# A DLRM tower on one core: Grams in eight pieces, ten tables by matmul, gathers paced over three buffers

### What is the reference?

```python
e = stack([tbl_f[ids[:, f]] for f in range(26)], axis=1)       # 2048 x 26 x 128
combined = concatenate([dense[:, None, :], e], axis=1)          # 27 vectors a sample
interactions = einsum('bfd,bgd->bfg', combined, combined)       # the Gram
z = concatenate([dense, interactions[:, TRIU_I, TRIU_J], dense], axis=1)
h = maximum(z @ W_top1 + b_top1, 0); h = maximum(h @ W_top2 + b_top2, 0)
y = h @ W_top3
```

### Which lines change?

- Ten tables are looked up (seven of 1000 rows, three of 1250, smallest first) and sixteen gathered. A pair has 86 chunks.
- `marks` is a ring of 28 chunks in which the halves lie one behind the other. VectorE marks the first seven halves of the next pair (`AHEAD`, four for pair 1) before the second Gram's layout; a half waits for the last one that used its chunks.
- The ids for the marks are 16-bit integers (before 32-bit), loaded in one DMA a pair after pair 0.
- A Gram has eight parts of 32 matmuls. Between any two stand transposes or one to three of the four products of a layer part, by the order in `even_gram` and `odd_gram`. In pair 0, where there is no layer yet, the first Gram has the transposes of tile 1 between, the second nothing. The last Gram stands in one piece but for `pair_rows`.
- The transposes of tiles 0, 2 and 4 come after the third group of look-ups of their own pair (`EARLY`); those of the later even tiles stay in the Gram before.
- `emb` has three buffers. A gather waits for the point of TensorE's order that lies 0.7 pair before its own share of the pair (`pace`, `places_of`, `PACE_LEAD`), the points being weighted with lengths written in the code.
- `pair_dots` and `y_sb` have one buffer; the dense features have four pairs' room and are loaded for two pairs at once.
- At the start the first id columns are loaded before the first table, the dense features and two weights before the last table, and VectorE splits the first table before it waits for the row numbers. TensorE waits for the identity only before its first transposes.

```diff
-LOOKED_UP = 11
+LOOKED_UP = 10
-SLOTS = 2
+SLOTS = 3
+EARLY = 3
+PACE_LEAD = 0.7
+PIECES = 8
-MARK_SLOTS = 4
+MARK_CHUNKS = 28
...
-    small = by_size[LOOKED_UP - 1::-1]
+    small = by_size[:LOOKED_UP]
...
+    HALVES = 2 * LOOKED_UP
+    SIZES = [n // 2 for n in N_CHUNKS for _ in range(2)]
+    MARKS_AT = []
+    for size in SIZES:
+        at = MARKS_AT[-1] + SIZES[len(MARKS_AT) - 1] if MARKS_AT else 0
+        MARKS_AT.append(at if at + size <= MARK_CHUNKS else 0)
...
+    AHEAD = max(h for h in range(1, HALVES + 1) if sum(SIZES[:h]) <= MARK_CHUNKS)
...
-        id_cols = sb("id_cols", [P, LOOKED_UP, 2 * P], i32)
-        marks = sb("marks", [P, MARK_SLOTS, HALF_CHUNKS, 2 * P], fp32r)
+        id_cols = sb("id_cols", [P, LOOKED_UP, 2 * P], mybir.dt.int16)
+        marks = sb("marks", [P, MARK_CHUNKS, 2 * P], fp32r)
...
         def pace(t, n):
...
+            due = (GATHERED * t + n) / (2 * GATHERED) - PACE_LEAD
+            behind = [place[1:] for place in reached if place[0] <= due]
+            return behind[-1] if behind else None
...
-                for n in range(QUAD // 4 * part, QUAD // 4 * (part + 1)):
+                for n in range(QUAD // PIECES * part, QUAD // PIECES * (part + 1)):
...
+            def even_gram(i):
+                layer(i - 1, 0)
+                gram(2 * i, 0)
+                flip(2 * i + 1, 0)
+                layer(i - 1, 1, range(0, 1))
+                gram(2 * i, 1)
+                layer(i - 1, 1, range(1, 3))
+                gram(2 * i, 2)
+                flip(2 * i + 1, 1)
+                layer(i - 1, 1, range(3, 4))
+                gram(2 * i, 3)
+                layer(i - 1, 2, range(0, 2))
+                gram(2 * i, 4)
...
+                layer(i - 1, 3, range(1, 2))
+                gram(2 * i, 7)
+                layer(i - 1, 3, range(2, 4))
...
+            def odd_gram(i):
+                layer(i - 1, 4, range(0, 2))
+                gram(2 * i + 1, 0)
+                next_flip(0)
+                layer(i - 1, 4, range(2, 3))
+                gram(2 * i + 1, 1)
+                pair_rows(2 * i)
...
+                third_layer(i - 1, range(0, 1))
+                gram(2 * i + 1, 6)
+                next_flip(3)
+                gram(2 * i + 1, 7)
+                third_layer(i - 1, range(1, 2))
...
+            lay_out(0)
+            for i in range(1, pairs):
+                lay_out(2 * i - 1)
+                for h in range(4 if i == 1 else AHEAD, HALVES):
+                    mark(i, h)
                 lay_out(2 * i)
                 if i + 1 < pairs:
-                    mark_table(i + 1, 0)
-                    mark_table(i + 1, 1)
+                    for h in range(AHEAD):
+                        mark(i + 1, h)
             lay_out(tiles - 1)
```

More of the change, by code:

```diff
@@ L149, in tower @@
         s_act = sem("mlp_activations")
-        s_out = [sem(f"out_stored_{b}") for b in range(2)]
+        s_out = sem("out_stored")
         block = ctx.enter_context(nc.Block())
@@ new lines, in tower @@
+        reached = []
+        for i in range(pairs):
+            spent, whole_pair = 0, sum(place[2] for place in places_of(i))
+            for signal, value, length in places_of(i):
+                spent += length
+                reached.append((i + spent / whole_pair, signal, value))
+        def pace(t, n):
+            due = (GATHERED * t + n) / (2 * GATHERED) - PACE_LEAD
+            behind = [place[1:] for place in reached if place[0] <= due]
+            return behind[-1] if behind else None
@@ new lines, in _ @@
+            pe.wait_ge(s_zeroed, 1)
+            last = pairs - 1
+            for i in range(pairs):
+                looking_up(i, range(LOOK_FIRST))
+                if i == 0:
+                    pe.wait_ge(s_ident, 16)
+                if i < EARLY:
+                    for k in range(GROUPS):
+                        flip(2 * i, k)
+                looking_up(i, range(LOOK_FIRST, LOOK_GROUPS))
+                if i == 0:
+                    for part in range(0, PIECES, 2):
+                        grams(0, part)
+                    for part in range(PIECES):
+                        gram(1, part)
+                    pair_rows(0)
+                    continue
+                if i == 1:
+                    pe.wait_ge(s_weights, 16 * 5)
+                    pe.wait_ge(s_w1d, 1)
+                even_gram(i)
+                if i < last:
+                    odd_gram(i)
@@ L440, in _ @@
+            for part in range(PIECES):
+                gram(tiles - 1, part)
+                if part == 3:
+                    pair_rows(tiles - 2)
+            layer(last - 1, 4)
+            layer(last - 1, 5)
             pair_rows(tiles - 1)
             third_layer(last - 1)
-            first_layer(last)
-            second_layer(last)
+            for q in range(H1C + H2C):
+                layer(last, q)
             third_layer(last)
```

351 lines of the change are left out of this document (181 added, 170 removed).

### What does the profiler show before the change?

The page is one execution under the profiler, slowest core; times in us unless marked ns, Lnnn a source line. Parts: engine busy times, 40 slices in busy tenths (PEclk is TensorE's granted clock), DMA queues, the critical chain, the costliest instruction groups (busy, mean ns, idle before and its releaser), DMA issues.

```text
span 435.3 us, 14355 instructions
## 1 busy us (share of the span) xinstructions
PE 388.4 (89%) x6336; PEld 340.2 (78%) x6336; DVE 276.7 (64%) x829; ACT 142.9 (33%) x204; POOL 260.2 (60%) x244
## 2 busy tenths in 40 slices
PE   0965857999999989999979999999899999899998
PEld 0854745977789877998859887898679988899776
DVE  4997808993739924794719927596439927496220
ACT  3535222323333333223332243333332343243322
POOL 6774777776576544788766546658567987700000
PEclk9996977999999999999998999999999999999999
DMA  7945362333213321233223322133122222200000
GB/s 268 414 130 160 106 240 58 93 110 87 57 46 97 85 76 44 55 93 94 67 54 87 90 69 62 48 90 115 40 56 56 92 75 69 59 7 2 5 3 0
DMA packets 15903, 37.65 MB, mean 86 GB/s; under 512 B 5349, under 2 KB 7149, under 8 KB 15842
## 3 DMA queue, kind: packets, MB, share of 16 engines
q1 hardware_dynamic: 8162, 20.99, 14.1%
q0 software_dynamic: 7680, 15.74, 13.9%
HBM read 36.71 MB, written 0.01 MB: 84 GB/s over the span
## 4 chain that ended last, share of the span: by engine, by line
PE 67%; DVE 23%; issue 6%; DMA 2%; ACT 1%; SPq 0%; DVEq 0%
PE flip_ps L311 25%; DVE marks L486 18%; PE gram_ps L333 12%; PE mlp_ps L357 10%; PE flip_ps L293 8%; PE mlp_ps L366 6%; PE mlp_ps L359 3%; DVE lo L494 2%; PE mlp_ps L385 2%; DVE dots L464 1%; PE pairs_ps L345 1%; DMA row_no<-row_numbers 1%; DVE pair_dots L472 1%; DMA hT<-small_rows 1%; ACT hi L571 0%
## 5 line engine op out<-in xcount | busy, mean ns | idle before, releaser
L275 POOL DMA_INDIRECT emb<-tbl,idx x240 | 260.0, 1083 | 120.5 <-issue 52.6
L486 DVE TENSOR_SCALAR marks<-id_cols,row_no 125x256 fp32r<-125x256 int32 x768 | 225.4, 372 | 2.7 <-PE flip_ps L311 2.5
L311 PE MATMUL flip_ps<-marks,hi 125*128 125x256 f32 x768 | 197.3, 297 | 19.0 <-DMA ident<-eye 10.7
L311 PE MATMUL flip_ps<-marks,lo 125*128 125x256 f32 x768 | 187.8, 283 | 0.2 <-issue 0.2
L311 PEld LDWEIGHTS flip_ps<-marks,hi 125*128 125x128 f32 x768 | 148.3, 193 | 31.0 <-DMA ident<-eye 10.7
L311 PEld LDWEIGHTS flip_ps<-marks,lo 125*128 125x128 f32 x768 | 148.5, 193 | 0.0
L464 DVE STREAM_TRANSPOSE dots<-gram_ps 128x864 f32<-128x864 f32 (+1 forms) x32 | 25.3, 829 | 126.3 <-PE gram_ps L333 126.3
L530 ACT COPY feats<-flip_ps 128x512 f32<-128x512 f32 (+1 forms) x48 | 52.6, 1096 | 140.9 <-PE flip_ps L311 135.9
L333 PEld LDWEIGHTS gram_ps<-feats 128*27 128x27 f32 x4096 | 45.4, 106 | 28.2 <-issue 25.5
L333 PE MATMUL gram_ps<-feats 128*27 128x27 f32 x4096 | 55.5, 194 | 12.9 <-issue 12.5
L450 ACT COPY feats<-flip_ps 128x512 f32<-128x512 f32 x64 | 41.9, 661 | 60.9 <-PE flip_ps L293 60.9
(11 more groups left out here) (23 smaller groups left out, 65.8 us busy)
## 6 DMA issues: line engine op xcount, KB each, us to landing
id_cols<-ids_in_pairs SPq DMA_DIRECT2D x16, 512.0 KB, 4.0
emb<-tbl,idx POOLq DMA_INDIRECT x240, 2.6
id_cols<-ids_in_pairs SPq DMA_DIRECT2D x8, 384.0 KB
feats<-small_rows SPq DMA_DIRECT2D x4, 640.0 KB, 7.5
dots<-small_rows SPq DMA_DIRECT2D x2, 512.0 KB, 7.7
hT<-small_rows SPq DMA_DIRECT2D x2, 512.0 KB, 8.2
dense_sb<-dense_columns SPq DMA_DIRECT2D x8, 128.0 KB, 2.3
w1p_sb<-w_pairs SPq DMA_DIRECT2D x1, 702.0 KB
```

The lines of the kernel that those rows point to most:

```text
L275: nc.gpsimd.indirect_dma_start(emb[:, v, (f - 1) * P:f * P], None, tables[order[f - 1]][:, :], bass.IndirectOffsetOnAxis(ap=idx[:, t, orde ...
L311: last = nc.tensor.matmul(flip_ps[:, m % FLIP_BANKS, 2 * (s % 2):2 * (s % 2) + 2, :], part[s][0:R[s], half * x + c, :], marks[0:R[s], h % ...
L486: last = nc.vector.tensor_scalar(marks[0:R[s], h % MARK_SLOTS, c, :], id_cols[0:R[s], s, :], row_no[0:R[s], s, half * x + c:half * x + c + ...
```

### How long did it take before?

| what | value |
|---|---|
| median of three runs | 436.96 us |
| the profiled execution's own time | 437.13 us |
| its span, first to last instruction | 435.3 us |
| instructions | 14355 |
| TensorE (PE) busy, matmuls | 388.4 us, 89% |
| VectorE (DVE) busy | 276.7 us, 64% |
| ScalarE (ACT) busy | 142.9 us, 33% |
| POOL busy, 240 gathers | 260.2 us, 60% |
| mean granted TensorE clock | 0.976 |

### Faster or slower?

Change in run time: -8.9%.

The changed kernel takes 399.34 us (median; 397.45 to 400.20), the kernel before on the same chip 437.11 (436.92 to 440.75): ratio 0.9112, interval 0.9054 to 0.9170. The forecast was 399 in 389 to 418. The profiled execution took 400.2 us, its span 398.3.

The account below looks back on a forecast made before the run. VectorE's marks were taken to end each pair's look-up half, TensorE the other half. Ramp 87.7 + six pairs of 45.3 + tail 35.5 = 395.0, + 1.8 outside the span + 2.5 late gathers = 399 us; range 389 to 418.

Parts of the forecast that it names:

- Ten tables and the ring: Look-up half of a pair: 58 marks remain for 76, 21.2 us for 25.0, VectorE still ending it by about one us.
- The pieces: Grams cut into eight pieces of 32 matmuls: all 2.7 us of stops a pair go, changes of work cost +2.1.
- round trips: TensorE's changes between layer product and Gram: 0.155 us each, 16 a pair for some 2.5, +2.1 us a pair.
- the half: TensorE's half of a pair, with layers, Grams and transposes: 24.1 us, before 24.5.
- The rival in which the stops stay: TensorE's stops inside Grams remain: +2.7 us a pair, 415 us; chance 0.14, shared with dearer changes of work.
- The odd half "just fits": 28 marks ahead (8.6 us) and the Gram's layout (2.4) fit an odd half of about 11 us; otherwise a us lost.
- The ramp: Start up to pair 1's layer product 0: 87.7 us, before 102.76, bounds 84 to 93.
- The tail: Last stretch, even Gram interleaved with three layers, second Gram bare: 35.5 us, bounds 34 to 38.
- POOL: Gathers that wait for a mark of progress sometimes come late and delay TensorE: 2.5 us added in all.
- three in twenty-five: Share of POOL's waiting gathers taken to be long, from three of 11.39, 5.12 and 14.61 us in the kernel before.
- POOL as the bound (415): Rival: every pair from the second on has one long gather, 9.4 us extra, so POOL bounds: 415 us, chance 0.17.
- Half-width ids: VectorE's marks with 16-bit ids: no change taken; could lose 0.134 us a mark (486 us, chance 0.05) or gain 0.067.

Follow-up runs that it names:

- the first experiment: The kernel before with ten tables looked up and sixteen gathered, nothing else of the change: 415.81 us, ratio 0.9435.
- The experiments with bursts: The changed kernel with its Grams in the old order inside the pairs, quarters of 64 matmuls: 408.25 us; the same also without later id loads: 405.74 us.
- without id loads: The changed kernel with Grams in quarters of 64 matmuls, pairs 1 to 7 marking pair 0's ids again instead of loading their own: 405.74 us, ratio 0.9235.
- The reordered ramp: The changed kernel with first table loaded before first ids, pair 1's ids loaded earlier, seven halves marked before the first layout, not four: 395.27 us, ratio 0.9016.

### Why was the prediction right, and where its terms were not?

*Ten tables and the ring: right.* Ten tables gave the forecast time in the first experiment, with 2 us a pair and 10 in the ramp; the ring moves eight marks more, worth 1.7 to 2 us a pair. The look-up half took 21.8 us on the mean, forecast 21.2, and VectorE ends it by 0.7. That the first experiment hit 415 was luck in part: the ramp gave more than forecast, the pairs less, and its chip was slower.

*The pieces: right in sign, mis-sized.* My reason for the stops, instructions that arrive too slowly, holds by the packets above; that they fall at no fixed place is so within a Gram, not within the program. I had priced stops removed at 2.7 us a pair and round trips at 2.1, a net gain of 0.6, with 0.3 more for the odd Gram's start. The experiments with bursts measure the net: 46.4 and, without id loads, 46.1 against 44.6, so 1.5 to 1.8 us a pair. The round trips cost about what I said: the block of two products takes 0.53 us between pieces and 0.43 bare, the block of four 1.06 and 0.87, a piece 0.35 and about 0.30 (half of the quarter's 0.60). But four transposes followed by a layer product take 0.49 us, and in the earlier trace rows, followed by Gram matmuls, 0.59: the new order also makes changes cheaper that were there before, which I had not counted. So the half is 22.7 us, forecast 24.1. The rival in which the stops stay is refuted: one stop of 0.5 us between 68 and 360.

*The odd half "just fits": right, as a tie.* The marks ahead end where the odd Gram ends.

*The ramp: 3.4 us too short.* The step that failed is its start: I had the first split at 6.5 us, and it started at 8.37, because the first ids were put ahead of the first table on SP's queue and ScalarE's copy of it waited for that table; with the order turned it starts at 6.42. The splits and marks took 39.3 us, forecast 38.4. And I had costed the id load at nothing, with the Gram of 12 us to hide it; that holds in the pairs and not in pair 1, where VectorE stood 4.93 us for it and came 0.8 us late to the first Gram's transposes (the Gram ended at 57.3, they start at 58.14). The second Gram took 5.7 us for 4.7, at a granted clock of 0.50 (60.5 to 65.5), which was in no term. The reordered ramp gave 2.7 us back for its three edits together; what each of them is worth was not measured.

*The tail: 4.2 us too short.* I took it as nearly bare. The last Gram has no layer product between its pieces and stopped for 1.82 us: my own reasoning on bursts applied there and I hadn't applied it. Then the clock fell, which was in no term: 16 products of layers 4 and 5 took 5.24 us, where they have 3.56 at full clock (373.76 to 377.32 in the tail of the reordered ramp). Stop and clock are 3.5 of the 4.2.

*POOL: 2.5 us charged, nothing came.* No transposes waited for a gather. The longest gather was of 2.90 us. Two gathers amid the last train of 58 marks, released while marks were running:
```profile
342.89 0.94 POOL L328 DMA_INDIRECT emb<-tbl,idx  x1 [0.30 <-PE flip_ps L364]
...
350.38 0.94 POOL L328 DMA_INDIRECT emb<-tbl,idx  x1 [0.30 <-issue]
```
35 gathers were released by look-up products and none of these was long, so "three in twenty-five" doesn't carry over, and POOL as the bound (415) is refuted. The pattern that I had seen does stand: by my count over all 14 traces, 105 gathers started inside a train after more than 1 us of idle time, eight of them took 2.9 to 14.6 us, all but one of the eight until 0.1 to 0.2 us after their train's last mark, and no other gather inside a train took over 2 us. The 2.90 us here is one of the eight; what was wrong is how many there would be and that one would make TensorE late. The Trainium skill (SBUF — State Buffer, section "SBUF: two separate sides") has GpSimd fully locked out while a two-port VectorE instruction runs. In trains of back-to-back marks most gathers take the 0.94 us of any other, so either it gets in between two marks or a mark is no such instruction, and no run here tells which. Without pace the time stays, and with two buffers too, so either part of the change, taken away alone, is worth nothing here.

*Half-width ids: the marks right, the cover wrong.* The prediction set the 0.27 to 0.31 us between two marks against a length of 0.41 and read more than one element a cycle out of it; a distance of starts is not a length, and at its shortest it is 1.03 ns an element (0.263 us for 256), about the subtraction's 1.05. The rows don't show a faster mode. 58 marks take 18.05 us at either width; by the Trainium skill (VectorE: DVE Perf Modes, "What auto-detection actually checks") the faster mode for 16-bit data asks that every tensor be 16-bit, and the mark's output is 4 bytes, with which the two equal trains agree. The halved bytes, to which I had given no value, are worth up to 4 us, of which the ramp's 2.5 is the better supported and the 1.6 in the pairs is not shown to be theirs.

### What carries over to other kernels?

Where two engines meet at a join, count what each has left behind it: work moved ahead of the join is worth its full time until the other engine becomes the bound, and the pitch that says when needs a row over many instructions, not two starts. Where an engine stops for no reason that the profile shows, look whether it stops at the same instruction in two runs and what the instruction queue brought just before it went on. Put larger products between small matmuls wherever there are any, the ramp and the tail included. A sum that comes out right is no proof of its terms, nor is a median's difference proof of an edit: compare stretch by stretch, those that the edit doesn't touch too.

### What did the runs show of the hardware?

- Bursts of small matmuls with a weight load each (64 of each in 0.67 us) outrun the supply of instructions: they stop at the same matmuls in two kernels with the same order, mostly for 0.4 to 2 us, 17.8 us in all in the kernel with bursts, 15.9 with the id loads away, and go on 1.20 to 1.71 us after a 16 KB packet of the instruction queue has landed. In the ramp, with large loads under way, such stops reach 3.6 us.
- One stop of 1.4 to 2.0 us in otherwise equal tails goes with the clock behind it: in three of them (1.41 to 1.56 us) it stayed at 1.00, in five (1.68 to 1.97 us) it averaged 0.72 over the next six us, 1.7 us in time. In the kernel with bursts, another order of work, stops of 1.68 in the tail and of 1.74 us in a pair were followed by 1.00, and one of 1.68 in a pair by 0.72: the stop alone isn't the rule.
- A mark's pace goes with the gathers beside it: 0.269 us where few are left, 0.311 (18.04 / 58) with gathers back to back, at 16 bits as at 32. Fewer marks per gather made each slower.
- Gathers of 5 to 15 us, three before, didn't come in the other kernels, whose longest were 4.33 us with 32-bit ids and 4.50 without id loads. All came after over 1 us of idle time inside a train of marks, and with no pace, where no gather in a train had waited, there were none. Why one such gather in thirteen stays until the train ends and the others don't is open.
